# Vision tower on one core: the first zero products as 32 of 16 columns instead of 3 of 256

### Which function is being tuned?

```python
h = patches @ W + b; h = concat([class_token, h]) + pos_embedding   # 16 x 37 x 256
h = h + attention(layernorm(h))    # 16 heads of 16, rotary, relative positions, causal
n = layernorm(h)
s = sigmoid(n @ gate_w.T)          # 32 experts, 8 chosen from 4 of 8 groups
h = h + sum(combine * (silu(n @ w_gate) * (n @ w_up)) @ w_down) + shared(n)
```

### What was edited?

The count of the first zero products goes from 3 to 32, and their width from 256 columns to 16. The weights of each stay 128x128, and the other calls keep 256 columns. A product is four instructions (two weight loads and two matmuls), so 29 more of them put 116 instructions ahead of everything that TensorE does later.

```diff
-WARM_UP, TAIL_FILL = 3, 4
+WARM_UP, TAIL_FILL = 32, 4
...
-            def keep_clock(count, bank):
+            def keep_clock(count, bank, columns=256):
 
                 for _ in range(count):
-                    nc.tensor.matmul(ps[:, bank, 0:256], idle[:, 0:128], idle[:, :], start=True, stop=True)
+                    nc.tensor.matmul(ps[:, bank, 0:columns], idle[:, 0:128], idle[:, 0:columns], start=True, stop=True)
...
-            keep_clock(WARM_UP, 0)
+            keep_clock(WARM_UP, 0, 16)
```

### Where does the old version spend its time?

How to read it: one execution, slowest core, us unless ns; L and a number is a source line. 1 busy time by engine, 2 the same in 40 slices (tenths; PEclk the granted TensorE clock), 3 DMA queues, 4 the chain that set the end, 5 groups by cost and what they waited for, 6 DMA issues and landing times.

```text
span 250.1 us, 6430 instructions
## 1 busy us (share of the span) xinstructions
PE 240.8 (96%) x2149; PEld 225.1 (90%) x2149; DVE 145.9 (58%) x324; ACT 121.8 (49%) x255; POOL 91.9 (37%) x106
## 2 busy tenths in 40 slices
PE   7999998999799999999999999999999999999995
PEld 5877677987678999999999999999999999999994
DVE  1837899888363945655544645554464545456435
ACT  4223777767426546545345444534544453445430
POOL 1327252435405436533324243333424333342431
DMA  6970001212200006855535534444465455442002
GB/s 246 355 278 25 22 26 42 54 39 81 66 3 0 3 13 205 281 150 149 157 114 142 186 115 130 164 154 111 148 161 137 129 151 166 111 153 56 1 0 97
DMA packets 13907, 28.91 MB, mean 116 GB/s; under 512 B 1519, under 2 KB 4131, under 8 KB 13891
## 3 DMA queue, kind: packets, MB, share of 16 engines
q1 hardware_dynamic: 13459, 27.87, 36.4%
q10 hardware_dynamic: 432, 0.84, 0.9%
HBM read 27.33 MB, written 0.68 MB: 112 GB/s over the span
## 4 chain that ended last, share of the span: by engine, by line
PE 88%; DVE 4%; DMA 2%; issue 2%; ACT 1%; SPq 0%; DVEq 0%
PE ps L547 43%; PE ps L563 22%; PE ps L473 3%; PE ps L493 2%; PE ps L393 2%; DMA em<-emb 2%; PE ps L456 2%; PE ps L439 2%; PE ps L506 2%; PE ps L375 2%; PE ps L427 1%; PE ps L361 1%; DVE turned L808 1%; PE ps L575 1%; PE ps L337 1%
## 5 line engine op out<-in xcount | busy, mean ns | idle before, releaser
L1404 POOL TENSOR_TENSOR ac<-gu,cb 128x296 f32<-128x296 f32 x68 | 58.9, 868 | 98.5 <-DVE gu L887 98.5
L547 PE MATMUL ps<-xhi,whi 128*128 128x296 f32 x264 | 78.8, 298 | 0.1
L547 PE MATMUL ps<-xlo,whi 128*128 128x296 f32 x264 | 78.7, 298 | 0.0
L547 PE MATMUL ps<-xhi,wlo 128*128 128x296 f32 x264 | 78.6, 298 | 0.0
L887 DVE TENSOR_TENSOR gu<-sg,ps 128x296 f32<-128x296 f32 x68 | 31.2, 459 | 47.4 <-ACT sg L1196 44.4
L1196 ACT ACTIVATE sg<-ps 128x296 f32<-128x296 f32 x66 | 27.6, 418 | 53.4 <-PE ps L547 49.7
L547 PEld LDWEIGHTS ps<-xhi,whi 128*128 128x128 f32 x264 | 49.6, 188 | 0.7 <-issue 0.7
L547 PEld LDWEIGHTS ps<-xlo,whi 128*128 128x128 f32 x264 | 49.7, 188 | 0.0
L547 PEld LDWEIGHTS ps<-xhi,wlo 128*128 128x128 f32 x264 | 49.6, 188 | 0.0
L880 DVE TENSOR_TENSOR wlo<-wst,whi 128x768 fp32r<-128x768 f32 x30 | 28.7, 958 | 25.9 <-ACT whi L1184 25.9
L1184 ACT CAST whi<-wst 128x768 fp32r<-128x768 f32 x34 | 28.3, 836 | 26.2 <-PE ps L563 26.2
(11 more groups left out here) (122 smaller groups left out, 278.0 us busy)
## 6 DMA issues: line engine op xcount, KB each, us to landing
wst<-wexp SPq DMA_DIRECT2D x34, 384.0 KB, 4.0
cb<-combine SPq DMA_DIRECT2D x31, 296.0 KB, 3.7
wat<-wattn SPq DMA_DIRECT2D x4, 256.0 KB, 6.5
em<-emb SPq DMA_DIRECT2D x6, 144.0 KB, 6.1
em<-emb ACTq DMA_DIRECT2D x3, 272.0 KB, 4.7
em<-emb SPq DMA_DIRECT2D x3, 272.0 KB, 4.4
ve<-rel_v SPq DMA_DIRECT2D x1, 666.0 KB
out<-oT SPq DMA_DIRECT2D x4, 148.0 KB, 1.9
```

The costliest lines, as they stand in the source:

```text
L547: mm = nc.tensor.matmul(ps[:, 2 * pair + mat, 0:TH], w[:, slot, a:a + 128], x[:, m, half(t)], start=(k == 0), stop=(k == 3 * MC - 1))
L1404: nc.gpsimd.tensor_tensor(ac[:, r, :], gu[:, r if place is None else place, :], cb[:, slot, half(t)], ALU.mult).then_inc(act_ready, 1)
```

### How long did it take before?

| | before |
|---|---|
| time, median of 3 | 250.99 us |
| time of the profiled execution | 251.92 us |
| its span | 250.1 us |
| TensorE busy | 240.8 us (96%), 2149 matmuls |
| VectorE busy | 145.9 us (58%) |
| ScalarE busy | 121.8 us (49%) |
| chain of waits: TensorE | 88% |

### What was predicted before the run?

The prediction took TensorE to be the chain from 9.21 us on, with weight loads pricing the zero passes: 251.0 + 5.2 for the later start - 0.4 for short waits = 255.8 us, range 253.4 to 262.5 us.

### Faster or slower?

Change in run time: +4.0%.

| | before | after |
|---|---|---|
| time, median | 250.86 us (4 runs, 250.71 to 251.48) | 261.09 us (4 runs, 260.61 to 261.18) |
| ratio | | 1.0399, 95% interval 1.0377 to 1.0421 |
| time of the profiled execution | 251.92 us | 260.61 us |
| its span | 250.1 us | 258.7 us |
| TensorE busy | 240.8 us, 2149 matmuls | 251.1 us, 2207 matmuls |

The kernel became 4% slower. VectorE, ScalarE and GpSimd are busy as long as before (146.0, 121.8 and 91.8 us), so only TensorE has more to do.

What follows compares the result with a forecast made beforehand.

Steps and rivals of the forecast that it cites:

- the weight load sets the price of a zero pass: First zero products: each pass loads 128x128 float32 weights, costing 0.25 us at half clock and 0.126 us later.
- the old zero products were free under the wait for the first chunk: Kernel start: six zero passes cost 2.93 us from 1.20 us on, before the first patch chunk came at 4.45 us.
- little of a delay would be caught up behind: After the start: TensorE is the chain, so of 5.2 us late perhaps 0.4 us is recovered.
- The 0.4 us that I took off for short waits: Behind the patch products: short waits on TensorE's chain would absorb perhaps 0.4 us of the delay.
- about 18 passes by then: First zero products: passes at 0.25 us each until TensorE's clock rises near 5.8 us.
- the other 46: Remaining zero passes after the clock's rise: 0.126 us each, ending near 11.6 us.
- end of the zero passes: Kernel start: all 64 zero passes done near 11.6 us, the clock having risen near 5.8 us.
- four passes of the first patch chunk: Right after the zero passes: the first chunk's four passes take 1.0 us.
- thirty passes of the five split chunks: After the first chunk: thirty split passes of about 0.135 us each, 4.0 us.
- start of the second half: End of the split passes: reached at 16.6 us instead of 11.36 us, 5.2 us late.
- the strongest way upwards: Kernel start: clock stays at half speed through thin products and patch products start slow, about 264 us; no separate chance given.
- the 116 places: Moved later code: could remove or add a stall such as 1.17 us of issue at 66.48 us; counted as nothing.

Runs made afterwards that it cites:

- the second pair: The changed kernel and the kernel before, each run and profiled once more without edits: 261.15 us against 252.36 us, ratio 1.0370.

### Why was the prediction right on the side and wrong on the size?

The prediction was 255.8 us, 4.8 us above the 251.0 us of the kernel before; it became 261.09 us, 10.2 us above 250.86 us. That is inside the range stated, and the loss is more than twice the forecast one.

**The main cause.** The first zero products became 64 passes that each load weights of 128x128 float32, and those loads, not the columns, set the price, at the lower of TensorE's two clock levels from the first pass to the last. The 64 passes took 13.84 us instead of the 2.93 us of six, so the first patch product started at 15.04 us instead of 4.45 us, on the engine that sets the end. With weights of 16 columns and all else alike, count and place of the instructions included, they took 1.89 us and the kernel 250.89 us. With 96 columns and the same loads, which brought the clock up on the way, the patch products of the second half began 4.87 us earlier than with 16: about half of the loss is the clock. The Trainium skill, page "TensorE: Matmul & The Clock Gate", section "LDWEIGHTS (loading the stationary operand)", puts a load at its number of weight columns divided by 1.2, in ns: 107 ns for 128 columns. By that rule, the trace agrees at the higher clock, with 0.110 us a pass; at the lower clock a pass took 0.214 us, twice the page's figure, and the measurement decides.

**Right: what bounds, and that it is not absorbed.** The prediction said that the weight load sets the price of a zero pass, that the old zero products were free under the wait for the first chunk, and that little of a delay would be caught up behind. The patch products of the first half were done 10.06 us later (those of the second half began at 21.42 us instead of 11.36 us), and the rest of the kernel took the same time to 0.3 us in the six profiles with other code places (237.2 to 237.5 us), however long the start was. The 0.4 us that I took off for short waits was not found as such.

**Wrong: the moment at which the clock rises.** The prediction let the zero passes run at half clock only until 5.8 us, "about 18 passes by then", and the other 46 at full clock. The rise had been read from a kernel in which wide products ran early on, and was carried over as a moment in time. It did not come: with 16 columns the passes kept their step of 0.214 us to the end at 15.04 us, and the clock rose only near 17.7 us, with the wide patch products. That one step made three terms too small:

| term | forecast | measured | with 96 columns instead |
|---|---|---|---|
| end of the zero passes | 11.6 us | 15.04 us | 11.60 us |
| four passes of the first patch chunk | 1.0 us | 2.11 us | 1.00 us |
| thirty passes of the five split chunks | 4.0 us | 4.28 us | 3.95 us |
| start of the second half | 16.6 us | 21.42 us | 16.55 us |

The last column is the kernel with 32 zero products of 96 columns, whose time was 255.18 us: up to the second half, the forecast was a good one for a kernel whose clock rises during the zero products. That its first line fits so well is partly luck: I had 0.25 and 0.126 us for a pass at half and full clock, and 0.214 and 0.110 us were measured, and the rise came at about 7.5 us and not at 5.8. The 5.8 us was also read too early: in the profile that it came from, the patch products' weight loads took 0.34 us at half clock and 0.19 us at full, and the load that began at 6.11 us still took 0.29 us, the next one, at 6.50 us, 0.19 us. The second profile of the same kernel had 0.19 us from 6.03 us on. That the whole time fits too is luck as well: the kernel before took 252.71 us on that chip, so the loss was 2.5 us and not 4.8, with a gain behind the start that I had put at nothing (below). The same page of the Trainium skill, section "What's actually happening", says that the throttled state is the default and that activity releases it; in this trace a TensorE that was busy without a gap for 13.84 us got no such release, and with 8 wide products ahead of 24 thin ones the granted clock even fell from 1.00 to 0.51 at 11.0 us in the midst of thin passes.

I had this case, as the strongest way upwards: "64 passes of 0.25 us end near 17 us", 264 us. It was the mechanism that happened, and its time lay above the upper end of my range, 262.5 us; that the result still fell inside is because a pass took 0.214 us and not 0.25, and because of the gain below. What spoke for 5.8 us was one rise behind wide products; no row of the kernel before showed thin products raising a clock.

**Missed, and small: the moved code.** I counted nothing for the 116 places. They took away a stop of 1.17 us in the second part of the context products of the second half, a part that took 2.87 us before and 1.39 us after. The kernel before had it in both of its profiles (1.17 and 1.16 us), none of six profiles of kernels with other places had it, and behind the start of the second half the kernel before took 238.7 us and all others 237.2 to 237.5. In the profiles the gain is there each time, under a loss of up to 10 us at the start; with the weights of 16 columns, where the start costs nothing, the span was 248.2 us against 249.6 us of the kernel before with the same start of the second half (10.87 and 10.88 us). What it is worth in the usual time is less sure: beside the narrow weights' median of 250.89 us, the three executions of the kernel before on that chip with a mean granted clock of at least 0.998 took 251.14 to 251.63 us, some 0.5 us more and not 1.4.

**What stays open.** What makes the stop is not known; only that it stood where the old code places were. Why thin passes leave the clock down was not taken apart further than the width of the product. The two spans of the first profiles differ by 8.6 us, those of the second pair by 9.3 us, and the medians by 10.2 us in the first comparison and by 8.8 us in the second. Part of this is which execution was profiled: in the first comparison the one before was 1.06 us above its median and the one after 0.48 us below. Half a microsecond lies in when the second half began in the two profiles of the kernel before (10.88 or 11.36 us), where it waited for the split chunks. Beside the experiments, 12 of 17 executions of the kernel before had a mean granted clock of 0.991 to 0.993 and took 252.2 to 253.6 us, and the other five 0.998 to 1.000 and 250.6 to 251.6 us; none of the 12 has a profile that shows where the clock was down, so a part of the ratio of 0.9936 for the narrow weights may be this and not the code.

### What carries over to other kernels?

Filler products are priced by their weight load: a product of 16 columns with 128x128 float32 weights costs 0.110 us a pass at full clock and 0.214 us at half, as much as one of 96 columns, and in these profiles it kept the engine busy without waking its clock. If a filler is to raise the clock, take one that a trace has shown to do it (here 96 columns, near 7.5 us, or 256, by 4.5 us) and let it end before the data it covers has landed; if instructions are only to be moved, use narrow weights (64 passes in 1.89 us).

When a rise of the clock is carried over from one profile to another kernel, carry over the work that came ahead of it, not the moment. And to find where a change at the start ends up, take the span minus the first common point of the chain: here it separated 10 us of cause from 1.4 us of a second one in one subtraction.

### What did the runs show of the hardware that was not expected?

- A TensorE that is busy without a gap stayed at half clock for 13.84 us with 16-column products, in two profiles of two, and with 96 columns and the same loads rose near 7.5 us. With thin passes behind wide ones the granted clock fell to half at 11.0 us, some 4.8 us after the last wide product and with no idle time.
- Once the wide patch products run, the rise came after a time that varies: some 2.7 us after the first of them in the changed kernel, 3.1 us with the narrow weights, 5.4 us with 16 products, and 5.7 us behind the 24 thin ones.
- A stop of 1.16 to 1.17 us of issue sits at one point of the old code in both profiles of it, and none of the six profiles with all later instructions moved, by 52 or by 116 places, has it.
